# Unread products in TensorE's waits, a reordered second projection with its bias behind it, and shared products between the router's chunks

### What does this kernel compute?

```python
x = x + xattn0(layernorm(x), ctx, ctx)   # 8x256 tokens of 256; windows of 128, 16 heads of 16
x = x + ffn0(layernorm(x))               # shared expert (512 wide) + 2 of 16 experts (256 wide)
x = x + xattn1(layernorm(x), ctx)        # 16 heads of 16, each token against its sequence's 256 keys
x = x + ffn1(layernorm(x))               # 2 of 8 experts (1024 wide), softmax over the two logits

def ffn0(x):
    logits = einsum('btc,ec->bte', x, router_w)
    top_vals, top_idx = top_k(logits, 2); gates = sigmoid(top_vals)
    moe = sum over the two chosen e of gate_e * (silu(x @ gate_e) * (x @ up_e)) @ down_e
    sg, su = x @ shared_gate_w.T, x @ shared_up_w.T
    return moe + (silu(sg) * su) @ shared_down_w.T
```

### What was edited?

A helper `keep_running` issues matmuls of constants (the identity against the first columns of the constants) into a PSUM bank that nothing reads, at places in TensorE's list where it waits: the last turn of layer 0's projection, the first maxima of both layers, some attention steps, layer 1's router, inversion and the start of its experts. In the second projection the lists of TensorE, ScalarE and VectorE are put in another order (keys run ahead, their rests are cut between a chunk's combination and its normalisation). GpSimd adds the output bias only when all queries are cut, in both layers. In layer 0's router the router's results move to PSUM banks 6 and 7, one block of the shared expert's first chunk is multiplied behind each chunk's router product, and the dispatch products come right behind the router.

```diff
attP, misc = bank[:, 6], bank[:, 7]
-        rP = [bank[:, 1], bank[:, 3]]
+        spare = bank[:, 4]
+        rP = [bank[:, 6], bank[:, 7]]
         trR = bank[:, 4:6]
...
+            def keep_running(to, n, cols):
+
+                for _ in range(n):
+                    mm(to[:, 0:cols], ident, consts[:, 0:cols], start=True, stop=True)
+
             def project(l):
...
                 def turn_tokens(c, u):
+                    if l == 0 and c == NC - 1:
+                        pe.wait_ge(s["xT_ready"], c)
+                        keep_running(trT[:, 0], 3, 3 * P)
                     pe.wait_ge(s["xn_ready"], c + 1)
...
                     values(0)
-                    for c in range(NC - 1):
-                        keys(c + 1)
-                        values(c + 1)
-                        turn_tokens(c, c % 2)
-                        queries(c, c % 2)
-                    turn_tokens(NC - 1, 1)
+                    keys(1)
+                    values(1)
+                    keys(2)
+                    turn_tokens(0, 0)
+                    values(2)
+                    queries(0, 0)
+                    keys(3)
+                    turn_tokens(1, 1)
+                    values(3)
+                    queries(1, 1)
+                    turn_tokens(2, 0)
+                    queries(2, 0)
+                    turn_tokens(3, 1)
                     first_maxima(l, 0, 2)
...
                 for m in range(lo, hi):
+                    if l and m >= 2:
+                        if m == 2:
+                            pe.wait_ge(s["v_ready"], NC)
+                        keep_running(spare, 5 if m == 2 else 1, 3 * P if m == 2 else P)
                     after(pe, s["max_read"], m - 1)
...
                 s = B[l]
+                if l:
+                    keep_running(spare, 2, P)
                 pe.wait_ge(s["max_read"], 4 * KV[l])
...
                     for m in range(lo, hi):
+                        if isinstance(i, int) and i == 1:
+                            if l == 0 and m == 0:
+                                pe.wait_ge(s["v_ready"], NC)
+                            if l == 0 and m == 2:
+                                keep_running(spare, 5, 3 * P)
+                            elif m:
+                                keep_running(spare, 1, P)
                         after(pe, s["max_read"], i * NM + m - 1)
...
                             maxima(i + 2, SPREAD[l][p], SPREAD[l][p + 1])
+                        if p == 0 and isinstance(i, int) and 13 <= i < 13 + (1 if l else FIRST0):
+                            keep_running(spare, 2, 2 * P)
                         if p == 0 and not first:
...
                 def score(c, u):
+                    if l:
+                        keep_running(bank[:, 2], 2, 2 * P)
                     pe.wait_ge(s["xT_ready"], NC + c + 1)
                     after(pe, s["lg_ready"], c - 1)
+                    if c == 1:
+                        pe.wait_ge(s["x_att"], T)
                     for t in range(TC):
...
                     score(c, c % 2)
-                    if l == 0 and c == NC - 2:
-                        shared_up(0, 0)
+                    if l == 0:
+                        shared_up(0, c)
                     if c + 1 < NC:
...
                 s, S = B[l], NS[l]
+                if l:
+                    pe.wait_ge(s["routed"], 3)
+                    keep_running(bank[:, 2], 13, 3 * P)
                 pe.wait_ge(s["routed"], 4)
...
                 if l:
+                    keep_running(bank[:, 2], 6, 3 * P)
                     pe.wait_ge(s["routed"], 6)
...
                     pe.wait_ge(sh["w_in"], 3 * 16)
-                if c == 0 and m == 1:
-                    pe.wait_ge(s["lg_ready"], NC)
                 after(pe, sh["hid"], c * SHB + m - 1)
...
                 pe.wait_ge(sh["hid"], (c + 1) * SHB)
+                if c == 0:
+                    pe.wait_ge(B[0]["lg_ready"], NC)
                 after(pe, sh["x"], c)
...
                     turn_rows(i, i)
+                if l:
+                    pe.wait_ge(s["w_lo"], PIECES - 1)
+                    keep_running(bank[:, 0], 4, 3 * P)
                 pe.wait_ge(s["w_lo"], PIECES)
...
                     for c in range(NC):
-                        for m in range(1 if c == 0 else 0, SHB):
+                        if c == 0:
+                            dispatch(0)
+                        for m in range(SHB if c else 0):
                             shared_up(c, m)
-                            if c == 0 and m == 2:
-                                dispatch(0)
                         if c == NC - 2:
...
                     values(0)
+                    keys(1)
                     root(0)
-                    for c in range(NC):
-                        if c + 1 < NC:
-                            keys(c + 1)
-                            values(c + 1)
-                        turned(c, c % 2)
-                        if c + 1 < NC:
-                            root(c + 1)
-                        queries(c)
+                    values(1)
+                    keys(2)
+                    turned(0, 0)
+                    root(1)
+                    values(2)
+                    queries(0)
+                    keys(3)
+                    turned(1, 1)
+                    root(2)
+                    values(3)
+                    queries(1)
+                    turned(2, 0)
+                    root(3)
+                    queries(2)
+                    turned(3, 1)
+                    queries(3)
...
                             cut_all_high1(c + 1, c + 2)
-                    elif c == NC - 2:
-                        shared_gate(0, 0)
+                    elif c:
+                        shared_gate(0, c - 1)
...
                 for m in range(SHB):
-                    if c or m:
+                    if c or m == SHB - 1:
                         shared_gate(c, m)
...
-                def prepare(c, u):
+                def prepare(c, u, between=None):
                     if l:
...
                         dve.wait_ge(x_in[min(c, 1)], 16 if c == 0 else (NC - 1) * 16)
+                    if between is not None:
+                        between()
                     normalise(l, c, u, chain, c,
...
                     output_bias()
-                    prepare(0, 0)
-                    for c in range(NC - 1):
-                        prepare(c + 1, 1 - c % 2)
-                        keys(c + 1)
-                        queries(c)
+                    prepare(0, 0, lambda: keys(1))
+                    prepare(1, 1, lambda: keys(2))
+                    prepare(2, 0, lambda: queries(0))
+                    keys(3)
+                    prepare(3, 1, lambda: queries(1))
+                    queries(2)
                     first_maxima(l, 0, 2)
...
                             cut_low(1, c + 1)
-                    elif c == NC - 1:
-                        shared_hidden(0, 0)
+                    elif c > 1:
+                        shared_hidden(0, c - 2)
                     dve.wait_ge(s["r_mm"], c + 1)
...
                 if l == 0:
+                    shared_hidden(0, 2)
+                    shared_hidden(0, 3)
                     cut_low(0, FIRST0)
-                    shared_hidden(0, 1)
                     cut_low(0, FIRST0 + 1)
-                    shared_hidden(0, 2)
                     cut_low(0, FIRST0 + 2)
...
                 if l == 0:
-                    shared_hidden(0, 3)
                     cut_low(0, FIRST0 + 3)
...
                 pool.wait_ge(once["bias_step"], l * 5 + 4)
+
+                pool.wait_ge(s["qparts_ready"], NC)
```

### What did one profiled run look like?

How to read it: one execution, slowest core, us unless ns; L and a number is a source line. 1 busy time by engine, 2 the same in 40 slices (tenths; PEclk the granted TensorE clock), 3 DMA queues, 4 the chain that set the end, 5 groups by cost and what they waited for, 6 DMA issues and landing times.

```text
span 950.5 us, 23219 instructions
## 1 busy us (share of the span) xinstructions
PE 793.5 (83%) x8478; PEld 596.2 (63%) x8479; DVE 610.0 (64%) x1397; ACT 382.6 (40%) x750; POOL 235.5 (25%) x203
## 2 busy tenths in 40 slices
PE   5988997897897999987869999874029999999993
PEld 3545564654556888864525666563019999999992
DVE  3546777466745766759565888676975665556561
ACT  3425556342322322222324556655324444444440
POOL 1100000100014777742100000020033544444431
PEclk9986999798999999998976999875559999999996
DMA  9966402244324333339625320167332333333334
GB/s 267 103 75 92 140 7 68 89 133 133 102 65 143 103 99 105 99 114 186 74 38 75 71 91 3 46 231 284 110 122 47 72 71 71 73 67 67 72 65 111
DMA packets 72973, 94.66 MB, mean 100 GB/s; under 512 B 14320, under 2 KB 58224, under 8 KB 72880
## 3 DMA queue, kind: packets, MB, share of 16 engines
q1 hardware_dynamic: 57088, 62.17, 27.6%
q0 software_dynamic: 13872, 29.24, 12.4%
q10 hardware_dynamic: 1952, 2.39, 0.7%
HBM read 63.09 MB, written 19.92 MB: 87 GB/s over the span
## 4 chain that ended last, share of the span: by engine, by line
PE 60%; DVE 16%; issue 6%; DMA 4%; ACT 3%; POOL 1%; POOLq 0%; DVEq 0%; SPq 0%; ACTq 0%
PE bank L879 16%; PE bank L892 13%; PE bank L672 5%; PE bank L693 4%; PE bank L798 3%; DVE arena L1606 3%; PE bank L641 3%; PE bank L864 2%; PE bank L749 2%; DVE neg_max L1316 2%; PE bank L659 2%; PE bank L787 2%; PE bank L790 2%; PE bank L687 1%; DMA sum_d<-arena,put_i 1%
## 5 line engine op out<-in xcount | busy, mean ns | idle before, releaser
L879 PE MATMUL bank<-arena 128*128 128x128 f16 x3024 | 303.8, 221 | 14.5 <-DVE arena L1611 12.5
L892 PE MATMUL bank<-arena 128*128 x1224 | 282.9, 275 | 4.7 <-DVE arena L1619 2.9
L879 PEld LDWEIGHTS bank<-arena 128*128 x3024 | 264.7, 99 | 31.5 <-issue 15.4
L1760 POOL DMA_INDIRECT arena<-xn_d,get_i x87 | 92.1, 1059 | 210.7 <-DVE arena L1606 100.1
L1184 ACT ACTIVATE arena<-bank,arena 128x128 f32<-128x128 f32 x312 | 86.4, 376 | 125.7 <-DMA arena<-in_exp_b 67.3
L1316 DVE TENSOR_REDUCE neg_max<-bank 128x2 f32<-128x512 f32 (+1 forms) x180 | 117.3, 684 | 28.7 <-PE bank L641 27.8
L892 PEld LDWEIGHTS bank<-arena 128*128 128x128 f16 x1224 | 120.2, 98 | 15.9 <-issue 13.1
L1056 ACT ACTIVATE arena<-bank 128x1024 f32<-128x1024 f32 x96 | 96.5, 1026 | 15.4 <-PE bank L659 15.0
L1770 POOL DMA_INDIRECT sum_d<-arena,put_i x39 | 63.3, 1622 | 111.9 <-DVE arena L1632 101.5
L1619 DVE TENSOR_TENSOR arena<-arena 128x512 f16<-128x512 f32 (+1 forms) x126 | 74.7, 593 | 4.3
L1744 POOL DMA_DIRECT2D xn_d<-arena x8 | 6.7, 840 | 276.4 <-DVE arena L1385 276.4
(11 more groups left out here) (185 smaller groups left out, 1129.4 us busy)
## 6 DMA issues: line engine op xcount, KB each, us to landing
arena<-arena SPq DMA_DIRECT2D x96, 128.0 KB, 5.2
arena<-in_exp_up SPq DMA_DIRECT2D x16, 512.0 KB, 3.7
arena<-in_exp_dn SPq DMA_DIRECT2D x6, 1024.0 KB, 6.4
arena<-in_exp_up SPq DMA_DIRECT2D x5, 1024.0 KB, 6.0
arena<-in_exp_b SPq DMA_DIRECT2D x39, 128.0 KB, 3.0
arena<-in_ctxT SPq DMA_DIRECT2D x8, 512.0 KB, 7.2
arena<-in_exp_dn SPq DMA_DIRECT2D x16, 256.0 KB, 4.0
xn_d<-arena POOLq DMA_DIRECT2D x8, 512.0 KB, 5.8
```

What stands on the lines that cost most here:

```text
L879: last = mm(upP[u][:, m // (UB // 2), m % (UB // 2) * P:(m % (UB // 2) + 1) * P], weights(e, 0, w, k * UPW[l] + m * P, P), rowsT[u][x][:, ...
L892: last = mm(yP[u], hidT[u][x][:, k], weights(e, 1, w, k * D, D), start=n == 0, stop=n == n_second - 1)
L1760: pool.indirect_dma_start(rows[i % 2], None, xn_d[l], bass.IndirectOffsetOnAxis(ap=get_i[:, i:i + 1], axis=0)).then_inc(s["rows_in"][i % 2 ...
```

### What were the times without the change?

| what | before |
|---|---|
| time, median of 3 runs | 954.8 us (952.94 to 958.06) |
| the profiled execution's own time | 952.44 us, span 950.5 us |
| TensorE matmul busy | 793.5 us (83%) |
| VectorE busy | 610.0 us (64%) |
| ScalarE busy | 382.6 us (40%) |
| GpSimd busy | 235.5 us (25%) |
| TensorE's share of the chain that ended last | 60% |
| VectorE's share of that chain | 16% |
| mean granted TensorE clock | 0.904 |

### What did the forecast say?

Where the change acts, TensorE, at half clock in several stretches, and VectorE were taken to bound the kernel in turn. Gains of 26 us less 3 made 23, taken as 22: 933 us, range 918 to 948.

### What happened to the run time?

Run time went down by 1.0%.

The changed kernel took 948.12 us (median of 8 runs, 939.9 to 955.37), against 957.59 us for the kernel before (8 runs, 948.52 to 960.99). The ratio is 0.9897, with a 95% interval of 0.9861 to 0.9932: about 1% faster. The forecast was 933 us, 918 to 948, so the gain was less than half of the forecast one. The profiled execution of the changed kernel took 950.87 us; that of the kernel before took 952.44 us, so the two traces differ by only 1.7 us of span, less than the medians do.

A forecast was written before the change was run, and what follows sets the result against it.

The forecast's parts named there:

- Start of layer 1's attention at full clock: Start of layer 1's attention, at clock 0.50 before: running it at full clock was to give about 5 us.
- Where TensorE waits: Claim that most unread products stand where TensorE waits for VectorE or ScalarE; 384 columns cost about 1.35 us at half clock.
- Layer 0's router and shared expert: Layer 0's router: shared blocks fill its waits and keep the clock up, but VectorE's own chain follows; 4 us gained.
- Layer 1's router: Layer 1's router: products at half clock take 3.58 us per chunk; 5 us gained, weight loads taking part back.
- Inversion and the start of layer 1's experts: The inversion and the experts' start were together to give 3 us.
- The second projection: Layer 1's projection: with keys cut early and the bias moved behind, VectorE sets the pace; stage ends 9 us sooner.
- Layer 0's late bias and its first attention steps: Layer 0: VectorE's first attention step waits for the whole bias, about 5 us lost; full clock there returns 2.
- The strongest way named for the other side: Products too sparse and in the way, both biases delay attention, loads absorb router gain: about 961 us; slower, chance 0.06.

### Why was the prediction right in its direction and wrong in its size?

The forecast was 22 us of 955 faster, the measured gain 1.0% (ratio 0.9897, 0.9861 to 0.9932). **The gain comes from the unread products: the changed kernel without them took 0.9991 of the time before (0.9962 to 1.002), and the kernel before with them alone 0.9923 (0.989 to 0.9955). The step of the forecast that failed most is that these products hold the clock at the start of layer 1's attention and gain 5 us: there they stood in the way at half clock, 10.1 us instead of 6.1 for eight steps of maxima, and the stretch took 39.0 us instead of 34.5.** Layer 0's shared products between the router's chunks gave nothing in the traces either. How much of the missing 12.5 us each of these explains in the medians is not shown; the account below is of the two traced executions. Term by term, as stretches between the same marks (a "step of maxima" is the two products from which VectorE takes the largest scores of two heads before the softmax):

1. *Start of layer 1's attention at full clock, 5 us gained: wrong, 4.5 us lost.* From the last query product to the first output projection it took 34.5 us before and 39.0 us after. This is the largest miss, 9.5 us. The forecast took for granted that the products hold the clock. They did not: granted clock 0.87 from 485 to 490 us and 0.50 (the 1.2 GHz level) from 490 to 515, although TensorE was busy 5.00 and 4.48 of 5 us in the two windows before 490. By the clocks of the windows the stretch spent about 31 us at half clock in either kernel: the products moved this spell by 3 to 4 us and did not shorten it. At half clock an unread product takes 0.72 us, and the two products of a step of maxima 0.54 us, together 1.26 us for each of eight steps, where VectorE's reduction takes 0.70 us. The eight took 10.1 us, against 6.1 us in the changed kernel without products. The two other traces with these products and the new order, with layer 0's early bias and with its old router, show the same fall of the clock at the same step and 39.1 and 39.0 us. With only these products left out the stretch took 34.2 us, and without any products 31.6; the whole time with only these left out was 0.9872 of that before (0.9838 to 0.9906), too near the changed kernel's to show the loss there. "Where TensorE waits" was nearly true at full clock, where such a product takes 0.42 us and a step 0.74 us, about as long as the reduction, and false at half clock.

2. *Layer 0's router and shared expert, 4 us gained: wrong, no gain (1.2 us lost in these two traces).* From the end of the attention to the first expert product: 123.2 us before, 124.4 us after. The last router product came 26.0 us after the last output projection, against 21.7 before, since each chunk's turn and copy now wait behind a shared block of 3.5 us. Then ScalarE cut three weight pieces (4.21 us) before the silu of the last shared block, VectorE waited for that and the next weights for VectorE's cut, with 3.96 us of load on the chain. With this part alone in the old order the trace gave the same 124.4 us; over all eight traced kernels the old order took 123.2 to 124.9 us and the new one 122.2 to 126.2. The time with the old order was 0.9947 (0.9904 to 0.999), which overlaps the whole change: whether the new order gives a little in the median is open.

3. *Layer 1's router, 5 us gained: right in kind, too large.* 21.6 us became 19.5. Of the three router groups on the chain the first ran at full clock (1.95 us); the next two took 3.22 and 3.23 us at half clock, with 1.66 and 1.71 us of unread products ahead of them: at half clock a chunk's round took 6.72 us (640.58 to 647.30), against 6.49 before, so there they stood in the way a little. The products do not own the whole gain: the changed kernel without them took 20.6 us here, and the kernel before with them alone 20.9. Where the clock held longer the gain was near the forecast: in the changed kernel without the products of the attention's start, two of the three groups took 1.95 us and the router 16.8 us, 4.8 less than before.

4. *Inversion and the start of layer 1's experts, 3 us gained: 2.0 us, but not shown to be the products'.* Up to the first expert product 59.8 us became 60.3, from there to the last 224.7 became 222.2. Without the products these took 59.8 and 223.0 us, so 1.7 of the 2.0 us came there too. In the inversion the products raised the clock from 0.50 to 0.90 for nothing. Windows of the kernel before, then of the changed one:

```profile
675.00:700.00 25.00, 5.61 (x68) 4.88 (x68) 24.34 (x23) 5.30 (x3) 5.18 (x3) 0.50 0.35 112
```

```profile
675.00:700.00 25.00, 17.02 (x103) 10.29 (x101) 24.57 (x23) 4.11 (x3) 6.85 (x4) 0.90 0.43 138
```

   VectorE (third pair of numbers) is busy 24.34 and 24.57 of 25 us: it sets the time there, and TensorE's clock does not.

5. *The second projection, 9 us gained: right, 8.5 us in the pair of traces and 5.5 to 6.8 us in the other kernels with the same order.* The late bias did free VectorE: the half of a combination that ran beside GpSimd's bias fell from 3.70 us to 1.59, and the half that had not met it took 1.68 us before and 1.69 after. The Trainium skill, "SBUF — State Buffer", section "Who interferes with whom", says that a VectorE instruction with two inputs in SBUF contends with a GpSimd instruction that reads SBUF; the trace agrees, by the 3.70 and 1.59 us. What kept the stage from more, by the chain of the changed kernel: the cut of chunk 1's keys was put ahead of the first normalisation, which now starts at 442.60 us instead of 431.54, behind TensorE's keys. Alone in the kernel before, this part took 0.9968 (0.9928 to 1.0008).

6. *Layer 0's late bias and its first attention steps, 3 us lost (5 by the bias, 2 returned by a full clock): right in the sum, 2.5 us, with both parts too large.* The bias is on the chain for 6.95 us (three of its four instructions), the first output projection comes at 85.8 us instead of 83.3. With the early bias put back into the changed kernel it came at 82.6 us, so that the bias cost 3.2 us, and the time was 0.9848 (0.9803 to 0.9893). The 2 us that a full clock was to return here did not come: with the products alone the mark is 83.0 us, 0.3 us sooner than before. That the two misses offset each other is luck.

7. *What the forecast did not have.* In the traced pair the experts of layer 0 took 130.9 us instead of 127.3, and layer 1's attention 112.3 instead of 115.1. The longer experts appear without the products (131.4) and with the products alone (131.0), but not with the projection's order alone (127.5); they go with a spell of half clock at their start: by the clocks of the windows it lasted about 10 us in the four traces with 130.9 to 132.1 us and about 3 us in the four with 127.3 to 129.9. Why the spell is longer in some is not shown.

These terms, with 0.4 us lost in layer 0's attention, sum to 3.2 us up to the last expert product, and the medians differ by 9.5. One execution of a kernel is not its median: the eight executions of the changed kernel spread from 937.9 to 953.3 us of span, with mean granted clocks of 0.944 and 0.925 at the two ends. Where the products gain their 0.8 to 0.9% of the time is not located: of the 4.1 us in points 3 and 4 the trace without any products has 2.7 as well. The Trainium skill, "TensorE: Matmul & The Clock Gate", section "What's actually happening", says that the point at which the clock is released varies from run to run of one kernel; the spread of the mean clock here, 0.925 to 0.944, agrees.

The strongest way named for the other side, products too sparse to hold the clock and standing in the way, did happen in layer 1's attention and in part of its router; it took gain away and did not turn the sign.

### What carries over to other kernels?

A product issued to keep the clock is free only if it also fits into its wait at half clock: price it at the slow rate, and check the granted clock right behind it before counting a gain. Count the clock only in stretches whose end TensorE sets; a rise of the mean granted clock in a stretch that VectorE fills buys nothing. When work is moved off one wait, look for the next instruction that waits for it in each engine's list: the bias left the projection and stood ahead of the first attention step.

### What did the runs show of the hardware?

The clock fell while TensorE was almost without gaps in the profile: after 5.00 and 4.48 of 5 us busy it went to 0.50 at about 488 us, and with the products alone in the kernel before it fell at 494.79 us in the middle of an alternation of small products that had been unbroken since 491.42. Busy time in the profile did not foretell it.

Executions of one and the same kernel before differ in their mean granted clock: at 0.898 the span was 956.7 us, at 0.918 it was 943.8, about 13 us for 0.020. The unread products alone raised the median clock from 0.899, in the kernel before measured beside them, to 0.929, and the median time fell by 6.2 us, where that rate would give about 19 (an estimate). That fits the windows of the inversion, where the products raised the clock while VectorE set the pace: a rise of the mean clock is worth less where it comes from filled waits.
